# Retention layer beside a mixture of experts: keys and values of a pair of heads stacked on the 128 partitions, the state product in diagonal 32x32 tiles

### Which function is being tuned?

```python
# L=4 layers, D=128, 8 heads of DH=16; X is 2 x 2048 x 128
def retention(x, Wq, Wk, Wv, Wg, Wo, gn_s, gn_b, Dm, cos, sin):
    Q, K, V = rotate(x @ Wq), rotate(x @ Wk, -sin), x @ Wv      # per head
    att = einsum('bhnd,bhmd->bhnm', Q, K) * Dm                  # Dm: causal, decays by head
    Y = einsum('bhnm,bmhd->bnhd', att, V)
    Y = (Y - mean(Y)) * rsqrt(var(Y) + EPS)                     # per head
    return swish(x @ Wg) * (Y * gn_s + gn_b) @ Wo
for i in range(L):
    Yr = retention(layer_norm(X), ...) + X
    X = gelu(layer_norm(Yr) @ W1[i]) @ W2[i] + Yr
# out = x + (the above on xn) + mixture_of_8_experts(xn), xn = layernorm(x)
```

### Which lines change?

The scores of a sub-chunk are now made for a pair of heads at once: K is written twice, each time with one head of the pair masked, the two copies beside each other, so that the keys of head 0 come out on partitions 0 to 63 and those of head 1 on 64 to 127, and Q is used unmasked. V is first copied out whole and then rearranged by four ScalarE copies into a tile with the same stacking, and the values use 128x32 tiles over both heads, half as many matmuls. The block mask and the decay are applied when VectorE reads the sums of K and V from PSUM, ahead of the scan, the scan moves to the end of the step, and the state product reads the scanned state in 32x32 tiles on the diagonal. The output of attention is in one PSUM bank, not two. Names and counts of semaphores that follow from this are left out below.

```diff
...
-HEADMASK = BLOCKDEC + P
+HEADMASK = BLOCKDEC + 32
...
-    c[:, BLOCKDEC:BLOCKDEC + P] = (feat[:, None] == feat[None, :]) * dec[:, None]
+    c[:, BLOCKDEC:BLOCKDEC + 32] = (feat[:, None] % 2 == np.arange(32)[None, :] // DH) * dec[:, None]
...
-        vpad = sb("vpad", [P, 2, GC, 2 * D])
-        qT = sb("qT", [P, 2, 3, GT])
-        kT = sb("kT", [P, 2, GT])
-        probs = sb("probs", [P, 4, 2 * GT // 2])
+        vtok = sb("vtok", [P, GC, D])
+        vpair = sb("vpair", [P, 2, SUBS, D])
+        qT = sb("qT", [P, GT])
+        kT = sb("kT", [P, SUBS, 2, HP])
+        probs = sb("probs", [P, 4, GT])
         halfsums = sb("halfsums", [P, 32, SUBS + 1])
         state = sb("state", [P, 32, SUBS + 1])
         nothing = sb("nothing", [P, 32])
-
-        smask = sb("smask", [P, 4, 32, SUBS])
...
-            ("w1a", 1, -2, ha_ready), ("w1b", 5, -2, hb_ready), ("rt", 7, -1, z1_ready), ("tq", 2, 1, qa_ready),
+            ("w1a", 1, -2, ha_ready), ("w1b", 5, -2, hb_ready), ("rt", 7, -1, z1_ready), ("tq", 2, 1, q_ready),
...
-        def y_bank(a):
-            return bank[3 + a]
...
-            def scores(par, j):
-
-                for a in range(2):
-                    c = cols(2 * j + a, HP)
+            def scores():
+
+                for i in range(SUBS):
                     for r in range(4):
                         rows = cols(r, 32)
-                        last = pe.matmul(place(f"s{r}")[halves[a], cols(j)], kT[rows, par, c], qT[rows, par, 0:2, c],
-                                         start=True, stop=True, tile_position=(32 * r, HP * a))
-                        if j == GC - 1 and a == 1:
+                        last = pe.matmul(place(f"s{r}")[:, cols(i, HP)], kT[rows, i].rearrange("p m n -> p (m n)"),
+                                         qT[rows, cols(i, HP)], start=True, stop=True, tile_position=(32 * r, 0))
+                        if i == SUBS - 1:
                             last.then_inc(scores_psum[r], 1)
 
-            def earlier(par):
+            def values(par):
 
                 for i in range(SUBS):
                     for r in range(4):
-                        last = pe.matmul(y_bank(i % 2)[cols(r, 32), cols(i // 2, HP)], smask[:, r, :, i],
-                                         qT[:, par, 2, cols(i, HP)], start=False, stop=False,
+                        last = pe.matmul(y_bank[cols(r, 32), cols(i, HP)], vpair[:, par, i, cols(r, 32)],
+                                         probs[:, r, cols(i, HP)], start=i == 0, stop=False,
                                          tile_position=(0, 32 * r), skip_group_check=True)
                 return last
 
-            def values(par, pairs):
-
-                for j in range(GC):
-                    for m in range(2):
-                        for r in pairs:
-                            for a in range(2):
-                                last = pe.matmul(y_bank(a)[cols(r, 32), cols(j, HP)],
-                                                 vpad[halves[a], par, j, cols(2 * r + m, 32)],
-                                                 probs[halves[a], r, cols(2 * j + m, HP)], start=j == 0 and m == 0, stop=False,
-                                                 tile_position=(HP * a, 32 * r), skip_group_check=True)
+            def earlier():
+
+                for i in range(SUBS):
+                    for r in range(4):
+                        rows = cols(r, 32)
+                        last = pe.matmul(y_bank[rows, cols(i, HP)], state[rows, :, i], qT[rows, cols(i, HP)],
+                                         start=False, stop=False, tile_position=(32 * r, 32 * r), skip_group_check=True)
                 return last
 
-            def sums(par, a):
+            def sums(a):
 
                 for j in range(GC):
                     for r in range(4):
                         last = pe.matmul(place(f"kv{a}")[cols(r, 32), cols(j, 32)],
                                          qk[halves[a], j, P + 32 * r:P + 32 * r + 32],
-                                         padded_heads(vpad[halves[a], par, j, cols(r, HP)]),
+                                         vtok[halves[a], j, cols(r, 32)],
                                          start=True, stop=True, tile_position=(HP * a, 32 * r))
                 return last
 
...
                     gating(2, 3)
                 if sa:
                     pe.wait_ge(kT_ready, n(0))
-                    pe.wait_ge(qb_ready, n(0))
+                    pe.wait_ge(q_ready, n(0))
                     for r in range(4):
                         free(f"s{r}", t)
-                    for j in range(GC):
-                        scores(par, j)
+                    scores()
                 if sp_:
                     if t == -1:
                         pe.wait_ge(v_centred, 1)
...
                     transposes("t2", lambda j: xhat2[:, j, :], t2_psum)
                 if sa:
                     need(pe, y_ready, n(-1))
-                    pe.wait_ge(probs_ready[1], n(0))
-                    values(par, (0, 1))
+                    pe.wait_ge(vpair_ready, n(0))
                     pe.wait_ge(probs_ready[3], n(0))
-                    values(par, (2, 3)).then_inc(av_done, 1)
+                    values(par).then_inc(av_done, 1)
                 if sf:
                     free("w1a", t)
                     pe.wait_ge(x2T_ready, n(-2))
                     mm(place("w1a")[:, :], w1_all[:, layer_of(t - 2), 0:P], x2T[:, :]).then_inc(w1a_psum, 1)
                 if sa:
-                    pe.wait_ge(smask_ready, n(0))
-                    earlier(par).then_inc(inter_done, 1)
+                    pe.wait_ge(scanned, n(0))
+                    earlier().then_inc(inter_done, 1)
                 if sf:
                     free("w1b", t)
                     mm(place("w1b")[:, :], w1_all[:, layer_of(t - 2), P:2 * P], x2T[:, :]).then_inc(w1b_psum, 1)
...
                     transposes("tk", lambda j: qk[:, j, P:2 * P], tk_psum)
                     free("kv0", t)
                     pe.wait_ge(v_ready, n(1))
-                    sums(1 - par, 0)
+                    sums(0)
                     free("kv1", t)
-                    sums(1 - par, 1).then_inc(kv_psum, 1)
+                    sums(1).then_inc(kv_psum, 1)
 
...
+            def pair_heads(par):
+
+                for m in range(2):
+                    for a in range(2):
+                        dst = vpair[cols(m, HP), par, a:SUBS:2, :].rearrange("p j (r w d) -> p j r w d", w=2, d=DH)
+                        src = vtok[cols(a, HP), :, :].rearrange("p j (r w d) -> p j r w d", w=2, d=DH)
+                        last = act.copy(dst[:, :, :, m, :], src[:, :, :, m, :])
+                last.then_inc(vpair_ready, 1)
 
             def expand(n):
 
...
                         gate_copy(2)
                         gate_copy(3)
                         even_rows(2)
-                        act.wait_ge(cleared, 3)
                     act.wait_ge(v_psum, n(1))
-                    need(act, av_done, n(-1))
-                    act.copy(padded_heads(vpad[:, 1 - par].rearrange("p j c -> p (j c)")),
-                             place("v")[:, :].rearrange("p (r w d) -> p r w d", w=2, d=DH)).then_inc(v_ready, 1)
+                    need(act, kv_psum, n(0))
+                    act.copy(flat(vtok), place("v")[:, :]).then_inc(v_ready, 1)
                 if sg and t == STEPS:
                     expand(n)
                 if sf:
...
                                    scale=ln_sb[:, 0:1]).then_inc(x2T_ready, 1)
                 if sg and t < STEPS:
                     expand(n)
+                if sp_:
+                    if t == -1:
+                        act.wait_ge(cleared, 3)
+                    act.wait_ge(v_ready, n(1))
+                    need(act, av_done, n(-1))
+                    pair_heads(1 - par)
                 if sa:
                     act.wait_ge(inter_done, n(0))
                     need(act, zT_ready, n(-2))
                     need(act, var_psum, n(-1))
-                    for a in range(2):
-                        src = y_bank(a)[:, 0:GC * HP].rearrange("p (j n) -> p j n", j=GC)
-                        dst = slice(a, 2 * GC, 2)
-                        act.copy(ysb[:, par].rearrange("p (j n) -> p j n", n=HP)[:, dst, :], src)
-                        last = act.activation(ysq[:, :].rearrange("p (j n) -> p j n", n=HP)[:, dst, :], src, ACT.Square)
-                    last.then_inc(y_ready, 1)
+                    act.copy(ysb[:, par, :], y_bank[:, :])
+                    act.activation(ysq[:, :], y_bank[:, :], ACT.Square).then_inc(y_ready, 1)
                 if sf:
                     act.wait_ge(w1a_psum, n(-2))
                     need(act, w2_psum, n(-3))
...
                     act.activation(hT[:, 1, :], place("w1b")[:, :], ACT.Gelu_apprx_tanh).then_inc(hb_ready, 1)
                 if sp_:
                     act.wait_ge(tq_psum, n(1))
-                    need(act, inter_done, n(-1))
```

(68 more changed lines are left out.)

### What does the profiler show before the change?

The page is one execution under the profiler, slowest core; times in us unless marked ns, Lnnn a source line. Parts: engine busy times, 40 slices in busy tenths (PEclk is TensorE's granted clock), DMA queues, the critical chain, the costliest instruction groups (busy, mean ns, idle before and its releaser), DMA issues.

```text
span 715.0 us, 32997 instructions
## 1 busy us (share of the span) xinstructions
PE 644.1 (90%) x14236; PEld 513.7 (72%) x14236; DVE 503.9 (70%) x1530; ACT 384.3 (54%) x893; POOL 441.0 (62%) x424
## 2 busy tenths in 40 slices
PE   2787799869999889999999999999999999999764
PEld 1666577747877767777878788888888877887542
DVE  6697788811211558888888888888888888887541
ACT  4445566633243266656655666666566656666222
POOL 5267867701011377877777777777787777777440
PEclk9989999979999999999999999999999999999877
DMA  9920000023342000000000000000000000000001
GB/s 298 372 88 27 19 17 18 19 70 115 96 140 63 27 12 11 11 11 11 7 9 6 7 8 7 11 7 8 7 7 7 8 8 22 22 22 25 22 19 30
DMA packets 26849, 30.27 MB, mean 42 GB/s; under 512 B 3016, under 2 KB 21456, under 8 KB 26448
## 3 DMA queue, kind: packets, MB, share of 16 engines
q1 hardware_dynamic: 23344, 21.32, 9.4%
q0 software_dynamic: 3072, 6.82, 3.1%
q10 hardware_dynamic: 288, 0.01, 0.0%
HBM read 18.70 MB, written 9.45 MB: 39 GB/s over the span
## 4 chain that ended last, share of the span: by engine, by line
PE 54%; POOL 4%; issue 4%; ACT 2%; DVE 2%; DMA 0%; POOLq 0%; DVEq 0%; ACTq 0%
PE bank L412 29%; PE bank L407 7%; PE bank L538 6%; PE bank L527 4%; PE bank L518 3%; PE bank L548 2%; POOL rstd L1067 2%; PE bank L577 1%; POOL rs L1067 1%; ACT xhat L708 1%; DVE stats L851 0%; POOL rows_now L1111 0%; DVE res L820 0%; ACT hT L786 0%; DVE probs L820 0%
## 5 line engine op out<-in xcount | busy, mean ns | idle before, releaser
L1067 POOL TENSOR_TENSOR rstd<-vare,power 128x16 f32<-128x16 f32 x64 | 187.4, 2929 | 21.9 <-DVE vare L984 18.4
L1067 POOL TENSOR_TENSOR rs<-ve,power 128x4 f32<-128x4 f32 (+1 forms) x68 | 76.5, 1125 | 73.1 <-DVE ve L860 64.5
L708 ACT ACTIVATE xhat<-res,nmr,rs 128x128 f32<-128x128 f32 x256 | 106.8, 515 | 18.2 <-POOL nmr L1084 18.2
L412 PE MATMUL bank<-wqkv_all,xT 128*128 128x256 f32 (+1 forms) x512 | 101.0, 341 | 0.0
L412 PEld LDWEIGHTS bank<-wqkv_all,xT 128*128 128x128 f32 x512 | 76.8, 196 | 24.9 <-issue 17.0
L1137 POOL TENSOR_TENSOR qk<-rc,rs_ 128x256 f32<-128x256 f32 x104 | 74.2, 734 | 32.9 <-DVE rs_ L820 32.9
L820 DVE TENSOR_TENSOR probs<-bank,cst 128x512 f32<-128x512 f32 x128 | 79.4, 682 | 4.9 <-PE bank L518 4.8
L412 PE MATMUL bank<-x2T,w_all 128*128 128x512 f32 x128 | 75.8, 678 | 2.6 <-ACT x2T L767 1.9
L778 ACT COPY ysb<-bank 128x256 f32<-128x256 f32 x64 | 24.1, 376 | 99.5 <-PE bank L527 99.5
L538 PE MATMUL bank<-probs,vpad 64*32 64x64 f32 x4096 | 63.7, 221 | 2.8 <-issue 2.8
L412 PE MATMUL bank<-w_all,hT 128*128 128x128 f32 x512 | 64.2, 280 | 0.8 <-ACT hT L786 0.8
(11 more groups left out here) (107 smaller groups left out, 1289.3 us busy)
## 6 DMA issues: line engine op xcount, KB each, us to landing
e_room<-in_ew SPq DMA_DIRECT2D x16, 256.0 KB, 3.3
slot_x<-e_hT SPq DMA_DIRECT2D x8, 320.5 KB, 13.2
e_room<-slot_x SPq DMA_DIRECT2D x8, 320.0 KB
slot_y<-e_room POOLq DMA_DIRECT2D x8, 320.0 KB, 4.4
xin<-in_x SPq DMA_DIRECT2D x4, 512.0 KB, 6.3
out<-xin SPq DMA_DIRECT2D x8, 256.0 KB, 2.3
ropec<-in_rope_c SPq DMA_DIRECT2D x2, 512.0 KB, 8.7
ropes<-in_rope_s SPq DMA_DIRECT2D x2, 512.0 KB, 10.0
```

What stands on the lines that cost most here:

```text
L412: return pe.matmul(dst, lhsT, rhs, start=start, stop=stop)
L708: last = act.activation(row(dst, j), row(x, j), ACT.Identity, bias=nmr[:, j:j + 1], scale=rs[:, j:j + 1])
L1067: return nc.gpsimd.tensor_tensor(out, v, power[:, 0:v.shape[1]], ALU.pow)
```

### How long did it take before?

| | |
|---|---|
| time, median of 3 runs | 717.56 us (717.12 to 717.61) |
| time of the profiled execution | 716.88 us |
| its span | 715.0 us |
| TensorE matmul busy | 644.1 us, 90% |
| weight load busy (overlaps the matmuls) | 513.7 us, 72% |
| VectorE busy | 503.9 us, 70% |
| ScalarE busy | 384.3 us, 54% |
| GpSimd busy | 441.0 us, 62% |
| TensorE's share of the chain that ended last | 54% |

### What was expected?

The prediction took TensorE as the limit; values (0.58 us less), scores (0.2 to 0.6 more) and state product (0 to 0.3 less) summed to about 0.3 us less a step, 10 us in all: 707 us, range 697 to 718.

### Faster or slower?

New time over old: 0.9904, so faster.

| | before | changed |
|---|---|---|
| median | 717.59 us | 711.43 us (708.63 to 712.07, 4 runs) |
| span of the profiled execution | 715.0 us | 710.3 us |
| TensorE records (matmul, and as many weight loads) | 14236 | 12188 |
| TensorE matmul busy | 644.1 us, 90% | 649.0 us, 91% |
| VectorE busy | 503.9 us | 480.3 us |

The ratio to the kernel before is 0.9904, with a 95% interval of 0.9874 to 0.9934: the change makes the kernel 1.0% faster, 0.3 points more or less.

What follows compares the result with a forecast made beforehand.

Steps and rivals of the forecast that it cites:

- TensorE is the limit, and what it saves counts in each step: Amid the pipeline TensorE is busy 20.00 of 20 us; a saving in a step counts some 32 times.
- The values save 0.58 us a step: Values on TensorE: 128 loads in 1.73 us become 64 at 18 ns, 1.15 us, so 0.58 us less.
- The scores cost 0.2 to 0.6 us more, at 18 to 24 ns per load: Scores on TensorE: still 64 records, only four tiles side by side, 128 weight columns each; 0.2 to 0.6 us more.
- the case that the prediction feared: Scores' 128-column loads don't overlap between row tiles, 45 ns or more each, kernel near 745 us; slower given 0.13.
- Its 745 us: Kernel time forecast if the scores' loads don't overlap: 2 us more a step against 0.7 saved.
- The state product saves up to 0.3 us: State product on TensorE: same count of records in smaller tiles, 0 to 0.3 us less a step.
- The chain ahead of the variance only delays GpSimd, inside slack: Step's start: the scan ahead of the variance on VectorE delays GpSimd by about 1 us, inside slack.
- VectorE and ScalarE stay off the path: VectorE some 0.7 us less; ScalarE gets extra copies but had 41.5 us idle; neither becomes the limit.
- The sum, 0.3 us a step and 10 us in all: Values, scores and state product on TensorE together: about 0.3 us less a step, 10 us in all.

### Why the gain was 1.0%, and which steps of the prediction held

The main cause: TensorE sets the time of a step, and on it the change gives with the values what it takes with the scores. The 64 weight loads of the values take 0.94 us where 128 took 1.73, but the 64 of the scores take 1.88 us where they took 0.96, and a new wait of 0.33 us stands at the head of each step. With the score matmuls put back into their old shape (64 weight columns, eight tiles) the kernel took 684.8 us, 4.3% under the kernel before and 3.4% under the changed one; the steady step went from 16.65 to 15.83 us. The 1.0% that was left comes from around the steady part: the sixteen steadiest steps are 3.3 us slower in sum, and the 4.7 us between the two profiled spans come from the first step behind the experts (2.0, or 3.1 from one output projection to the next), the seven steps after it (1.8) and the two in which the pipeline runs empty (3.5). In the first and the last of these steps TensorE waits for normalised rows behind the scores, 2.9 and 3.5 us before and 1.0 and 2.1 us after the change, so that the longer scores cost nothing there and the shorter values count; in the rest the kernel before had pauses that the changed one hardly has.

- **TensorE is the limit, and what it saves counts in each step.** Right. Half of the weight columns left out of the scores made the stretch 0.86 us shorter (1.88 to 1.02), and the step 0.86 us shorter (16.65 to 15.79). The kernel then took 688.1 us.
- **The values save 0.58 us a step.** Right in kind, and too small: 0.79 us, since the new loads took 14.7 ns each and not the 18 ns taken over from the old state product. Only 0.38 us of it is the count. With the values cut in two again, over all four column groups in turn, 128 loads took 1.32 us; the remaining 0.41 us is that the old code turned among two column groups at a time, or in which banks it wrote, which was not separated.
- **The scores cost 0.2 to 0.6 us more, at 18 to 24 ns per load.** This term was mis-sized: 0.92 us more, 29.4 ns per load (0.81 us more from their start to the next matmul). The prediction weighed four tiles against eight, but with 64 weight columns the same four tiles took 16 ns and eight tiles took 15. Here the width of the weights is what counts. The trace shows how: the loads start in groups of four, one for each row tile, 7 ns apart, and with 128 columns the next group starts some 110 ns later, with 64 columns 55 ns later. So the four row tiles' loads do overlap, which is why the case that the prediction feared, loads that don't overlap, did not come. (Its 745 us is also a wrong sum: 2 us more and 0.7 us saved in 32 steps would be 42 us more, about 759.) The Trainium skill, page "TensorE: Matmul & The Clock Gate", section "LDWEIGHTS (loading the stationary operand)", says that the time of a load goes by its columns, about columns / 1.2 in ns, and not by its rows: 107 ns for 128 columns, an estimate of 27 ns for each when four row groups overlap in full. The 110 ns from group to group and the 29.4 ns per load agree with it; the record of a single load does not, it lasts 186 ns in the steady steps. In the values, with weights of 32 columns, a group of four loads still takes 56 ns, so there the width is no longer what sets the time. The change halved the moved columns, and doubled the loaded ones, in a matmul of 32 rows.
- **The state product saves up to 0.3 us.** Right: from its start to the next matmul it went from 1.36 to 1.16 us, in the mean of sixteen steps. Most of it is pauses that some steps before had in it: the median of the sixteen went only from 1.23 to 1.16 us.
- **The chain ahead of the variance only delays GpSimd, inside slack.** This step failed. The delay was seen, the second reader of the same event was not: TensorE's second feed-forward product writes the bank that the variance leaves. It waited 0.33 us in every step, and ran 0.1 us longer behind it. With the variance read ahead of the chain, and nothing else changed, the steady step fell from 16.65 to 16.24 us and the kernel took 702.7 us, 1.9% under the kernel before.
- **VectorE and ScalarE stay off the path.** Right. With three of the four copies of V left out the kernel took 710.6 us, against 711.4, and the steps stayed at 16.64 us. VectorE's busy time fell by 23.6 us, and with the values cut in two again, which leaves that saving in place, the kernel took 734.2 us, 2.5% over the kernel before.
- **The sum, 0.3 us a step and 10 us in all.** The total of 711.4 us was in the range of 697 to 718, near the 707 forecast, but not as reckoned. In the sixteen steadiest steps the terms are -0.8 (values), +0.8 (scores), -0.2 (state product) and +0.4 (the wait and the longer product behind it), which makes 0.2 us more per step, as measured: 16.43 to 16.63. (The sums of K and V took 0.1 us more and the sums over the squares 0.1 us less, which cancel.) So the steady step missed its forecast by 0.5 us, and the gain outside of these steps, which made up for it, was in no term: that the total fell so near is luck.

The pauses of TensorE without a releaser go with the number of records: 3.5 us of them between 262 and 643 us before with 14236 matmul records, 0.5 us with 12188, and 6.9 us with 14236 again, when the values were cut in two in the changed kernel. The queue that carries instructions moved 113 packets before and 97 after. The 16 packets fewer are 0.26 MB, 16 KB each. The Trainium skill, page "Runtime: NRT & Kernel Launch", section "Instruction fetch mechanics", says that an engine's instructions are fetched in blocks of 16 KB, 256 instructions, and that the cost is mostly hidden. The number agrees: 2048 matmuls and 2048 loads fewer are 16 blocks. The traces also tie pause to fetch: between 250 and 680 us there are 8 pauses before, 2 after and 11 with the values cut in two, and every one of them ends 1.2 to 1.6 us after such a packet has ended. The longest one before ended at 307.73 us, and its packet at 306.43. That most of the cost is hidden agrees too, as 8 of some 85 packets before are followed by a pause.

What stays open: no run took the fetches away, so that TensorE waits for them is read from these times alone. How much of the gain outside of the steady steps is the pauses, and how much the waits for the normalised rows, no run separates.

### What carries over to other kernels?

When small matmuls are packed into tiles, count the weight columns as well as the moved ones: here 64 records with 128 weight columns took 1.88 us and with 64 weight columns 1.02 us, with the same 64 columns moved. When a chain is moved on a free engine, look up every reader of the event behind it, the PSUM banks handed on by it too: an idle VectorE cost 0.41 us of a full TensorE in each step. And check a predicted saving part by part along the span, since a total that fits can come from other parts than the forecast named, and count from a point on the engine that sets the pace, since a reading on another engine can move by 1 us itself.

### What was not expected of the hardware?

- Going over all four column groups of 64x32 tiles rather than two at a time brought 128 loads from 1.73 to 1.32 us; the banks they wrote differed too.
- Four diagonal 32x32 tiles took 17 ns per record (1.09 us for 64), more than the 128x32 tiles with the same moved columns (0.94 us, 14.7 ns, in the values).
- With 14% fewer TensorE records the steady step became regular, 16.64 or 16.65 us in most steps, where it was 16.0 to 18.1 us before. Behind the experts each pause of TensorE without a releaser ended 1.2 to 1.6 us after a packet of instructions.
